# Graph network, LSTM windows and normalizations in one kernel: batch-wise end, evictions shared with VectorE, first half in fp32, small loads from ScalarE

**Trace summary.** One profiled execution on the slowest core, in us unless ns is written; L12 is line 12 of the kernel. 1 busy time (PEld: TensorE's weight loads), 2 busy tenths in 40 slices (PEclk: granted clock), 3 DMA queues, 4 the chain that ended last, 5 costly groups with the idle time before them and its releaser, 6 DMA issues.

```text
span 719.3 us, 10625 instructions
## 1 busy us (share of the span) xinstructions
PE 706.8 (98%) x3774; PEld 459.0 (64%) x3774; DVE 604.6 (84%) x1206; ACT 538.4 (75%) x1200; POOL 101.8 (14%) x110
## 2 busy tenths in 40 slices
...
## 3 DMA queue, kind: packets, MB, share of 16 engines
...
## 4 chain that ended last, share of the span: by engine, by line
PE 93%; ACT 4%; POOL 1%; DMA 1%; DVE 1%; issue 1%; POOLq 0%; SPq 0%; ACTq 0%
PE ps L1134 14%; PE ps L1135 14%; PE ps L1136 14%; PE ps L1108 11%; PE ps L1148 7%; PE ps L1149 7%; PE ps L1150 7%; PE ps L1161 3%; PE ps L1163 3%; PE ps L1173 3%; PE ps L1174 3%; PE ps L1162 2%; ACT room L735 2%; PE ps L1097 1%; PE ps L1099 1%; PE ps L1098 1%
## 5 line engine op out<-in xcount | busy, mean ns | idle before, releaser
L702 ACT ACTIVATE gate<-ps,gate_bias 128x512 f32<-128x512 f32 (+1 forms) x504 | 294.1, 645 | 66.6 <-PE ps L1150 56.6
L1134 PE MATMUL ps<-h_hi,wih_hi 128*128 128x512 f16 (+1 forms) x408 | 142.1, 348 | 0.0
L1135 PE MATMUL ps<-h_lo,wih_hi 128*128 128x512 f16 (+1 forms) x408 | 141.8, 348 | 0.0
L1136 PE MATMUL ps<-h_hi,wih_lo 128*128 128x512 f16 (+1 forms) x408 | 141.8, 348 | 0.0
L640 POOL TENSOR_TENSOR rstd<-ssq,minus_half 128x2 f32<-128x2 f32 x64 | 59.3, 942 | 485.1 <-ACT junk_act L719 484.8
L711 ACT ACTIVATE gate<-cell 128x512 f32<-128x512 f32 (+1 forms) x144 | 83.9, 589 | 42.6 <-DVE cell L893 27.6
L1148 PE MATMUL ps<-prev_hi,whh_hi 128*128 128x512 f16 (+1 forms) x288 | 99.8, 347 | 0.0
L1149 PE MATMUL ps<-prev_lo,whh_hi 128*128 128x512 f16 (+1 forms) x288 | 99.8, 347 | 0.0
L1150 PE MATMUL ps<-prev_hi,whh_lo 128*128 128x512 f16 (+1 forms) x288 | 99.8, 347 | 0.0
L735 ACT ACTIVATE room<-ps,rstd 128x384 f32<-128x384 f32 x128 | 77.0, 601 | 15.0 <-POOL rstd L640 14.8
L1134 PEld LDWEIGHTS ps<-h_hi,wih_hi 128*128 128x128 f16 x408 | 39.9, 98 | 39.9 <-issue 6.9
...
## 6 DMA issues: line engine op xcount, KB each, us to landing
...
```

The source lines that it names most:

```text
L702: nc.scalar.activation(gate[c % STREAMS][slot_of(unit)][:, g, 0:w], ps[:, BANKS["x", c, unit][j], 0:w], ACT.Tanh if g == GG else ACT.Sigmo ...
L1134: nc.tensor.matmul(o, w_hi[:, g, :], x_hi, start=True, stop=False)
L1135: nc.tensor.matmul(o, w_hi[:, g, :], x_lo, start=False, stop=False)
L1136: last = nc.tensor.matmul(o, w_lo[:, g, :], x_hi, start=False, stop=s == 0)
```

**Starting point.**

| | before |
|---|---|
| time, median of 3 runs (range) | 722.04 us (721.69 to 722.73) |
| profiled execution: its time, its span | 721.19 us, 719.3 us |
| TensorE, VectorE, ScalarE, GpSimd busy | 706.8, 604.6, 538.4, 101.8 us |
| TensorE busy from 0 to 5 us, from 10 to 25 us | 3.77 of 5, 13.17 of 15 us |
| TensorE busy from 120 to 640 us | 520.00 of 520 us |
| granted TensorE clock, mean | 0.996 |

**Task.**

```python
h = relu(einsum('ts,bsh->bth', adj, x @ Wg0 + bg0))
h = relu(einsum('ts,bsh->bth', adj, h @ Wg1 + bg1))
for p in 1..4:                        # LSTM over windows of p steps, zero initial state
    last = lstm_last(Wih[p-1], Whh[p-1], bih[p-1], bhh[p-1], windows(h, p))
    h = h.at[:, p-1::p].set(last)     # the last step of each window is replaced
x = layernorm(x + h)
h3 = einsum('bjf,kfo->kbjo', x, W)    # three weights
out = diag(adj) @ h3[0] + triu(adj, 1) @ h3[1] + tril(adj, -1) @ h3[2] + bias
x = layernorm(x + out)
```

**Patch.** Four things, with new orders of tokens on all engines throughout:

- the last pair a2 of the third quad of chunk 7 is treated batch by batch (a1, b1) from ra to the store;
- VectorE (new token eg) evicts the fourth batch of each quad of chunk 7;
- in the first half of chunk 0, z is kept whole in fp32 (new token zf, in two quads, into the tile y), and gh is one fp32 product with Wg0 instead of three split ones; the second half's gz goes ahead of that gh on TensorE;
- the loads of adj, biases, Wg0, Wg1 and level 1 are issued by ScalarE instead of SyncE.

```diff
+DUAL = (CHUNKS - 1,)
     "SP": """
-        ld/.adj xf/0.0 xg/0.0 xg/0.1 ld/.bg ld/.w ld/.l1 ld/.2 xg/1.0 xg/1.1 ld/.3 ld/.4 ld/.post xt/0. xg/2.0
+        xf/0.0 xg/0.0 xg/0.1 ld/.2 xg/1.0 ld/.3 xg/1.1 ld/.4 ld/.post xt/0. xg/2.0 xg/2.1 xg/3.0 xg/3.1 xg/4.0 xt/1.
...
     "PE": """
-        gz/0.0:01 b0/.:2 b1/.:3 gh/0.0:01 gz/0.1:23 gy/0.0:01 gh/0.1:23 gk/0.0:01 gy/0.1:23 gz/1.0:45 gk/0.1:23
-        x/0.100:670 gh/1.0:45 gz/1.1:23 x/0.102:167 x/0.101:045 x/0.103:230 gy/1.0:45 gh/1.1:67 wp/.:1 gk/1.0:45
+        gz/0.0:01 b0/.:2 gz/0.1:45 gh/0.0:01 b1/.:3 gy/0.0:01 gh/0.1:45 gk/0.0:01 gz/1.0:23 gy/0.1:45 x/0.100:670
+        x/0.101:164 gk/0.1:01 gh/1.0:23 gz/1.1:67 x/0.103:540 x/0.102:123 gy/1.0:01 gh/1.1:23 x/0.201:546 gk/1.0:01
...
-        w/7.e:2 w/7.f:3 a/7.04:4 w/7.9:7 w/7.a:0 w/7.b:1 w/7.8:6 a/7.c2:3 a/7.e2:2 a/7.a2:5 a/7.82:4
+        a/7.04:1 w/7.a:5 w/7.9:7 w/7.b:6 w/7.8:1 a/7.e2:4 a/7.c2:0 a/7.a1:5 a/7.b1:4 a/7.82:5
...
     "ACT": """
-        ez/0.0 wh/.2 ez/0.1 wh/.3 ek/0.0 wh/.4 ez/1.0 ek/0.1 act/0.100g act/0.100i act/0.100o ez/1.1 th/0.100
+        ld/.adj ld/.bg ld/.w ld/.l1 zf/0.0 zf/0.1 wh/.2 ez/0.1 wh/.3 wh/.4 ek/0.0 ez/1.0 act/0.100g act/0.100i
...
-        sq/7.4 sq/7.5 ev/7.6 ev/7.7 ev/7.4 ev/7.5 sq/7.3 sq/7.2 sq/7.0 sq/7.1 ev/7.3 ev/7.2 ev/7.0 ev/7.1 sq/7.c
-        sq/7.d sq/7.e sq/7.f ev/7.d ev/7.c ev/7.f ev/7.e sq/7.b sq/7.a sq/7.8 sq/7.9 ev/7.a ev/7.b ev/7.8 ev/7.9
+        ev/6.9 ev/6.8 ev/6.a ev/6.b sq/7.6 sq/7.5 sq/7.4 sq/7.7 ev/7.4 ev/7.5 ev/7.6 sq/7.0 sq/7.2 sq/7.1 sq/7.3
+        ev/7.0 ev/7.1 ev/7.2 sq/7.c sq/7.f sq/7.d sq/7.e ev/7.e sq/7.a ev/7.d ev/7.c ev/7.a sq/7.b sq/7.8 sq/7.9
+        ev/7.8 ev/7.9
...
     "DVE": """
-        bb/. zl/0.0 bc/. wg/. gb/. eh/0.0 wl/.2 zl/0.1 ey/0.0 eh/0.1 wl/.3 ey/0.1 el/0.0 wc/. zl/1.0 el/0.1 wl/.4
+        wg/. gb/. bb/. wl/.2 eh/0.0 bc/. zl/0.1 ey/0.0 wl/.3 eh/0.1 wc/. el/0.0 wl/.4 ey/0.1 zl/1.0 c/0.100 hm/0.100
...
+        rr/6.84 ss/6.c4 uh/7.c4 vv/6.84 ul/7.c4 eg/7.7 ss/6.84 o/6.c4 rr/7.44 vv/7.44 ss/7.44 eg/7.3 o/6.84 rr/7.04
+        o/7.44 vv/7.04 eg/7.f ss/7.04 rr/7.e2 rr/7.c2 rr/7.a1 o/7.04 vv/7.e2 vv/7.c2 ss/7.e2 eg/7.b ss/7.c2 rr/7.b1
+        vv/7.a1 o/7.e2 ss/7.a1 vv/7.b1 rr/7.82 o/7.c2 ss/7.b1 vv/7.82 o/7.a1 ss/7.82 o/7.b1 o/7.82
...
+def by_dve(chunk, b):
+    return chunk in DUAL and b % QUAD == QUAD - 1
...
+                elif kind == "zf":
+                    q = int(what)
+                    if q == 0:
+                        act.wait_ge(first_quad, 1)
+                    elif at := fresh("gcn_sums", ("gz", 0, "0")):
+                        act.wait_ge(S["gcn_sums"], at)
+                    nc.scalar.activation(y[:, q * QUAD:(q + 1) * QUAD, :],
+                                         gcn_bank(("gz", 0, "0"))[:, q * QUAD:(q + 1) * QUAD, :],
+                                         ACT.Copy).then_inc(S["zf_ready"], 1)
...
+                elif kind == "eg":
...
+                    sums = ps[:, BANKS["w", c, what][0], :]
+                    nc.vector.tensor_scalar(gs[:, slot, b % QUAD, 0:3, :].rearrange("t k d -> t (k d)"), sums[:, 0:3 * D],
+                                            rstd1[:, b:b + 1], None, ALU.mult)
+                    nc.vector.tensor_scalar(gs[0:T - 1, slot, b % QUAD, 3, :], sums[0:T - 1, 3 * D:4 * D],
+                                            rstd1[0:T - 1, b:b + 1], None, ALU.mult).then_inc(S["g_dve_ready"], 1)
...
+                            if (c, half) == (0, 0):
+                                if at := fresh("zf_ready", ("zf", 0, str(k))):
+                                    pe.wait_ge(S["zf_ready"], at)
+                                last = nc.tensor.matmul(ps[:, bank, :], wg0_sb[:, :], y[:, some, :], start=True, stop=True)
+                                continue
```

More of the change, by code:

```diff
@@ new lines @@
+        x/1.211:1546 x/0.420:7023 r/0.420 r/1.211 x/1.320:7023 r/1.320 x/0.430:1546 x/1.301:702 r/0.430 x/2.101:370
+        x/1.311:2154 r/1.311 x/2.100:632 gy/2.1:01 gh/3.0:45 gk/2.1:01 gz/3.1:45 w/0.5:7 w/0.4:6 x/2.102:320 w/0.2:1
+        gy/3.0:45 w/0.7:3 w/0.6:2 x/2.103:760 w/0.3:4 w/0.0:5 w/0.1:7 x/2.200:236 a/0.44:0 x/1.321:4175 r/1.321
+        w/0.f:0 w/0.c:6 w/0.d:4 w/0.e:1 gk/3.0:23 x/2.201:756 a/0.04:4 w/0.a:0 x/2.210:1752 x/1.400:364 r/2.210
+        x/2.211:3641 w/0.8:7 w/0.b:5 r/2.211 x/2.300:236 w/0.9:5 a/0.c4:0 x/1.410:4213 r/1.410 x/2.301:607
@@ new lines @@
+        x/2.310:5421 r/2.310 gh/3.1:67 x/2.311:3054 x/1.420:2167 r/2.311 r/1.420 x/2.320:3054 r/2.320 x/2.321:2167
+        r/2.321 x/1.430:3054 r/1.430 x/2.400:216 gz/4.0:45 x/3.101:730 x/3.100:216 gy/3.1:23 x/2.410:7016 r/2.410
+        w/1.6:7 w/1.5:2 w/1.7:3 gh/4.0:01 gk/3.1:45 w/1.4:6 a/0.84:3 w/1.2:7 x/2.420:4536 r/2.420 gz/4.1:45
+        x/3.103:201 w/1.1:3 w/1.3:6 x/2.430:2045 r/2.430 x/3.201:167 x/3.102:204 gy/4.0:67 w/1.0:5 gh/4.1:01
+        gk/4.0:67 gz/5.0:23 a/1.04:4 w/1.9:5 x/4.100:674 x/3.211:6017 w/1.8:4 gy/4.1:23 r/3.211 gk/4.1:23
@@ new lines @@
+        x/3.200:546 w/1.b:7 x/4.101:015 x/4.102:234 x/3.210:6015 x/4.103:234 r/3.210 x/4.200:234 w/1.a:6 x/4.201:015
+        gh/5.0:23 a/1.44:4 x/3.300:067 x/3.301:150 w/1.d:4 gz/5.1:67 w/1.e:5 w/1.f:1 w/1.c:0 x/4.211:2367 r/4.211
+        x/3.310:1540 x/3.311:2367 r/3.311 r/3.310 x/4.210:2361 x/3.321:7540 r/3.321 r/4.210 x/3.320:7540 r/3.320
+        gy/5.0:67 gh/5.1:45 x/4.300:231 x/4.301:067 gk/5.0:23 x/3.400:145 x/4.310:0671 x/4.311:4235 r/4.311 r/4.310
+        x/3.410:4230 x/4.321:5671 r/3.410 r/4.321 x/4.320:4230 r/4.320 x/3.420:5671 r/3.420 x/4.400:423 gz/6.0:67
@@ new lines @@
+        x/5.100:051 x/3.430:4230 x/4.410:5671 r/4.410 r/3.430 x/5.101:567 gy/5.1:23 a/1.84:4 x/4.420:1052 r/4.420
+        w/2.0:3 gk/5.1:01 w/2.1:2 w/2.2:6 w/2.3:7 a/1.c4:4 x/5.102:501 x/4.430:2364 r/4.430 x/5.103:750 x/5.200:123
+        w/2.6:0 w/2.7:1 w/2.4:6 w/2.5:7 a/2.04:4 w/2.9:5 x/5.201:230 w/2.b:1 w/2.8:4 x/5.210:7623 r/5.210
+        x/5.211:0457 r/5.211 x/5.300:623 w/2.a:0 a/2.44:4 w/2.d:5 w/2.f:7 x/5.301:623 w/2.c:4 w/2.e:6 x/5.310:1023
+        r/5.310 gh/6.0:45 gz/6.1:67 x/5.311:1024 r/5.311 gy/6.0:67 a/2.c4:5 w/3.5:4 w/3.7:3 w/3.6:2 w/3.4:5
@@ new lines @@
+        gk/6.0:67 gh/6.1:01 a/2.84:3 x/5.320:4520 r/5.320 x/5.321:1673 r/5.321 gz/7.0:01 w/3.3:4 w/3.0:5 w/3.1:2
+        x/6.101:673 x/5.400:016 x/6.100:725 w/3.2:3 gy/6.1:67 gh/7.0:01 a/3.44:2 w/3.c:3 w/3.f:5 w/3.d:4 w/3.e:6
+        a/3.04:7 x/5.410:2013 r/5.410 w/3.9:2 w/3.b:4 w/3.a:5 w/3.8:3 gk/6.1:01 gz/7.1:67 x/5.420:5423 r/5.420
+        x/6.102:016 gy/7.0:23 gh/7.1:01 x/6.103:754 x/5.430:6237 r/5.430 x/6.201:540 x/6.200:162 gk/7.0:45 gy/7.1:01
+        a/3.c4:3 w/4.4:2 w/4.7:7 x/7.101:645 x/7.100:016 gk/7.1:45 x/6.210:3016 r/6.210 x/6.211:4530 r/6.211
@@ new lines @@
+        x/6.300:164 x/7.103:530 x/7.102:165 x/6.301:341 x/6.310:0635 r/6.310 w/4.6:4 w/4.5:6 x/7.201:103 x/7.200:514
+        a/3.84:7 x/6.311:2650 r/6.311 w/4.1:7 w/4.0:1 w/4.3:6 x/7.211:3425 r/7.211 x/6.321:0713 r/6.321 x/6.320:4250
+        r/6.320 w/4.2:7 x/7.210:1342 r/7.210 a/4.04:5 x/6.400:076 w/4.8:1 w/4.9:0 w/4.a:7 w/4.b:6 a/4.44:3
+        x/7.301:425 x/7.300:107 x/6.410:3641 r/6.410 x/7.311:2057 x/7.310:3641 r/7.311 r/7.310 x/6.420:2053
+        x/7.321:7641 r/7.321 r/6.420 x/7.320:7641 r/7.320 w/4.c:0 w/4.e:5 w/4.d:4 w/4.f:1 x/6.430:2376 r/6.430
@@ new lines @@
+        x/7.400:401 a/4.c4:7 w/5.6:6 w/5.5:5 w/5.7:4 w/5.4:7 a/4.84:2 w/5.3:3 w/5.2:0 x/7.410:1624 r/7.410 w/5.1:5
+        w/5.0:7 a/5.44:3 w/5.f:6 w/5.e:2 w/5.c:1 w/5.d:0 a/5.04:3 w/5.b:7 w/5.8:2 x/7.420:4563 r/7.420 w/5.a:1
+        w/5.9:0 a/5.c4:6 w/6.7:3 w/6.4:1 w/6.5:7 w/6.6:2 a/5.84:6 x/7.430:4507 r/7.430 w/6.1:6 w/6.0:1 w/6.2:0
+        w/6.3:7 a/6.44:3 w/6.d:2 w/6.c:6 w/6.f:1 w/6.e:7 a/6.04:3 w/6.8:0 w/6.9:2 w/6.b:6 w/6.a:1 a/6.c4:7 w/7.6:3
+        w/7.7:2 w/7.5:0 w/7.4:7 a/6.84:1 w/7.3:6 w/7.0:4 w/7.2:5 w/7.1:7 a/7.44:1 w/7.d:0 w/7.c:3 w/7.f:2 w/7.e:4
@@ new lines @@
+        act/0.100o act/0.101g th/0.100 act/0.101i act/0.101o th/0.101 ek/0.1 ez/1.1 act/0.103g act/0.103i act/0.103o
+        act/0.102g th/0.103 act/0.102i act/0.102o th/0.102 act/0.201g act/0.201i act/0.201o th/0.201 ek/1.0 ez/2.0
+        act/0.200g act/0.200i act/0.200o th/0.200 act/0.211g act/0.211i act/0.211f act/0.211o act/1.100g act/1.100i
+        th/0.211 act/1.100o th/1.100 act/0.210g act/0.210i act/0.210f act/0.210o act/1.101g act/1.101i th/0.210
+        act/1.101o th/1.101 act/0.301g act/0.301i act/0.301o act/0.300g act/0.300i act/0.300o ek/1.1 th/0.301
@@ new lines @@
+        act/1.300o ez/3.0 th/1.300 act/0.410g act/0.410i act/0.410f act/0.410o th/0.410 act/1.310g act/1.310i
+        act/1.310f act/1.310o th/1.310 act/0.420g act/0.420i act/0.420f act/0.420o act/1.211g act/1.211i th/0.420
+        act/1.211f act/1.211o act/1.320g th/1.211 act/1.320i act/1.320f act/1.320o th/1.320 act/1.301g act/1.301i
+        act/1.301o act/0.430g th/1.301 act/0.430i act/0.430f act/0.430o th/0.430 act/2.101g act/1.311g act/2.101i
```

(153 more changed lines are left out.)

271 lines of the change are left out of this document (54 added, 217 removed), and 4 rows, old and new, of the table n.

**Effect.** New time over old: 1.0057, so slower.

The changed kernel took 725.62 us, median of 8 runs (724.68 to 729.40), the kernel before 722.28 us in the same runs: the ratio is 1.0057, 95% interval 1.0037 to 1.0077. So it is slower by 3.3 us in the medians and by 4.1 us in the ratio, where 3.8 us less was forecast.

What follows compares the result with a forecast made beforehand. The prediction took TensorE, busy 706.8 of 719.3 us, to bound the kernel. From 722.04 us it took 2.0 at the start and 1.8 at the end, giving 718.2 us, range 716.0 to 720.8.

Steps and rivals of the forecast that it cites:

- a dozen gaps of some 200 ns: Middle: the reshuffled order opens small TensorE gaps and VectorE's fuller queue delays the end, 724.0 us; chance of slower 0.06.
- a new order of the middle can win nothing: Middle of the span: TensorE has no idle time there, so the change must pay at the two ends.
- Start, forecast 2.0 us less: Start: of 3.4 us of TensorE idle time 2.4 come back, less about 0.4 for the fp32 product.
- The term for the fp32 product: Start: one fp32 product costs TensorE about 0.4 us more than three split passes, an estimate.
- End, forecast 1.8 us less: End: four evictions moved to VectorE take 2.9 to 3.4 us from ScalarE, which sets the pace; 1.8 us net.

**Why the prediction was wrong.**

**The main cause: the new order stalled TensorE in the middle, where there was nothing to win and everything to lose.** The change rewrote all queues, and TensorE, without any idle time from 30 to 680 us before, idled 3.66 us there after. 2.89 us of it are one wait: a power of two statistics on GpSimd took 4.57 us, while VectorE ran four instructions from SBUF to SBUF without a gap (1.93, 0.69, 0.43 and 1.24 us). The eviction of a batch came late by that, and the next chunk's first matrix product needed its PSUM bank. With three of those instructions moved behind others on VectorE, one that reads PSUM put ahead, and TensorE's, ScalarE's and GpSimd's orders left as they were, the power took 0.70 us, the wait was gone, and the ratio to the kernel before fell from 1.0057 to 1.0015, with intervals that do not meet. The Trainium skill, page "SBUF — State Buffer", section "SBUF: two separate sides", says that a VectorE instruction in a two-port mode, or one with two SBUF inputs against a GpSimd instruction that reads SBUF, contends with GpSimd for one port pair, an exclusive lock for the whole instruction. The trace agrees that the power is held, 4.57 us in place of 0.70. It shows more: in that execution the power did not get in between four instructions in a row either, and in two others, with the same four beside it, it took 2.59 us, about the first of them and its own time, and TensorE waited 0.91 us.

**The prediction named this side of the risk and sized it wrongly.** It spoke of a dozen gaps of some 200 ns and gave slower 6 chances in 100. In the trace one gap of 2.89 us did most of it. The step that failed is "a new order of the middle can win nothing", taken as if it could also lose nothing: the sum has no term for the middle, and the trace has 3.66 us of loss there. A stretch in which the bounding engine is busy all the time is where a reordering can only cost.

**Start, forecast 2.0 us less: nothing came.** The forecast counted 2.4 of the 3.4 us that TensorE idled from 5 to 25 us as won, because the longest wait, 1.50 us for the split of Wg0, would go. (It read that wait as lying between 5 and 10 us; it ran from 9.12 to 10.62, and 0.67 us before it were a wait for a bias. The 3.4 us are right.) That wait did go, and so did the wait for LSTM weights. But it did not ask what the product that needs the first half's h would wait for next. On VectorE this h stood behind the preparation of level 1, which needs an 8 KB bias load that ScalarE issued last, at 4.74 us, and that landed at 11.0. So TensorE waited 1.84 us for h, and 0.43 us for a 64 KB load that ScalarE now issues; the wait for the bias stayed, 0.59 us, and one of 0.59 came behind 28 us. Idle time up to 30 us was 4.68 us against 4.61. With only VectorE's order changed there (bias and h first, level 1 behind), the product that needs h started at 13.09 us and not at 15.05, but the idle time fell to 4.29 us only; the ratio was 1.0023, which its interval of 1.0003 to 1.0043 doesn't part from 1.0057 by itself. Both orders mended gave 0.9996 (0.9986 to 1.0006), clear of the changed kernel's 1.0037 to 1.0077. In that trace the start idled 3.56 us, 1.05 less than before and not 2.4 less. The term for the fp32 product was about right: 1.96 us in one piece against 1.62 for the six split passes, 0.34 us and not 0.4.

**End, forecast 1.8 us less: about 1 us in the trace.** Idle time of TensorE behind 680 us fell by 1.05 us, but hardly where the forecast looked: two waits of 0.55 and 0.28 us near 690 us went, and the gaps before the last products that need evictions fell only from 2.45 to 2.25 us. The forecast priced what ScalarE is relieved of and took off a part for VectorE's load by judgement, without placing the evictions in VectorE's queue. VectorE, busy 9.55 of 10 us from 690 to 700 before, is busy 10.00 of 10 after. TensorE waits 2.00 us for its last eviction: the power for that eviction ended at 714.28 us, and the eviction began at 714.87, behind other work in the queue. The two last evictions on ScalarE wait for powers on GpSimd, which has one more of them now. From the end of the last product w to the end of the span it is 11.4 us after and 11.8 before. With the four evictions back on ScalarE the ratio was 1.0044 (1.0027 to 1.0062), not higher than 1.0057, so the times show no gain from the offload; the trace gives it about 1 us.

**What stays open.** With both queues mended the change still won nothing: 1.05 us less idle time at the start and 1.1 at the end went into 1.83 us of small waits in the middle and 1.5 us more busy time of TensorE. Of the waits in the middle, 1.06 us are a price of the mended order itself, which delays two later instructions on VectorE; without them the span would be 719.4 us, an estimate (720.5 less 1.06), and the kernel before had 719.3. Of the busy time, 0.34 us is the fp32 product; the last two products took 1.21 and 1.06 us at a granted clock of 0.50, but the kernel before paid nearly the same there (1.08 and 1.06), so the rest stays unexplained. How much of the stall in the middle an average execution has is not known: TensorE's wait was 2.89 us in one execution and 0.91 us in two others. Nor is the granted clock parted from it. It was 0.992 to 0.997 in the eight runs of the changed kernel (spans 723.0 to 727.4 us). With only the middle reordered, seven runs of twelve had 0.999 or more (spans 720.5 to 721.4), the other five 0.993 to 0.997 (722.4 to 723.0), so a part of that 0.42% goes with the clock. At one clock, 0.996, two runs of the changed kernel had spans of 723.0 and 723.1 us and two with both orders mended 720.7 and 721.1, so the two orders together cost about 2 us there.
